# Second expert layer of a decoder on one core: lists, comparisons, row buffer and collection for seven choices per token instead of eight

## The chip, the cores and the metric

The kernel runs on one core of a Trainium2 chip. Its engines are PE (matmuls and weight loads), DVE (vector), ACT (scalar), POOL (here mostly indirect DMAs, rows gathered and scattered by an index) and SP (issues plain DMAs); all DMAs of the core share 16 DMA engines. The metric is the device time of one execution in microseconds (us). Before the change it is 609.53 us, the median of three runs (609.02 to 609.59).

## The reference

Two decoder layers on 1024 tokens (8 batches of 128) of width 256. Each layer has two mixing steps and an expert layer, with a layer norm behind each step. The change touches the expert layer of the second one alone. Of it, this is what is computed (32 experts, top 8, threshold 0.8):

```python
probs = jax.nn.softmax(logits.astype(jnp.float32), axis=-1).astype(logits.dtype)
top_vals, top_idx = jax.lax.top_k(probs, TOP_K)
renorm = top_vals / jnp.clip(jnp.sum(top_vals, axis=-1, keepdims=True), 1e-12)
cum = jnp.cumsum(renorm, axis=-1)
num_keep = jnp.minimum(jnp.sum((cum < THRESHOLD).astype(jnp.int32), axis=-1) + 1, TOP_K)
active = jnp.arange(TOP_K)[None, :] < num_keep[:, None]
rw = top_vals * active.astype(top_vals.dtype)
rw = rw / jnp.clip(jnp.sum(rw, axis=-1, keepdims=True), 1e-12)
...
h = jax.nn.silu(g) * u
return (acc + h @ w_d.T * ce[:, None], None)
```

An expert is kept while the sum of the weights before it, normalized over all eight, is below 0.8. The weights come in falling order.

## The kernel before

The kernel has six stages in a row: two mixing steps and the expert layer e0 (64 experts, top 6, width 88), then the same with e1 (32 experts, top 8, width 96). Each engine has one instruction stream, written out by hand, and the streams meet by semaphores. An object `Experts` holds the sizes and buffers of one expert layer; `K` is the number of choices per token, `NT` the number of token tiles (for e1 32 experts and 8 extra tiles = 40). The functions from `load_pair` to `credits_pool` serve both layers.

Stage 6 (e1) goes like this.

- **Choice** (`stage6_dve`): the top eight logits of each token and their indices, softmax, the rule of 0.8, a mask over the 32 experts. `rank_pe` counts, by matmuls with triangular matrices, how many tokens before this one chose the same expert; `code_dve` packs expert, extra tile and rank of each choice into one number. L1836 to L1845 take the numbers apart again: `tile` (which token tile) and `place_of` (which of its 128 places), [P, B, K] in half precision.
- **Lists.** L1872 compares `tile` with a table of tile numbers: 128 x (8 batches x 40 tiles x K) flags. ACT multiplies them by the token's number (`name_act`, L937). `places_dve` (L944) compares, per batch, the places with a table of 128 place numbers, 128 x (128 x K), into one of two buffers; it waits until the list matmuls of two batches before are through. `lists_pe` (L974) adds, with K matmuls per batch, place by tile, into one bank: the token that stands at each place of each tile. `lists_dve` (L958 to L962) turns that into the index list. In all these arrays K is the innermost dimension.
- **Round.** POOL fetches the rows of a tile by the list (`fetch`, L997) and sends the weighted results to `y_rows` in HBM (`send`, L1003), at row k x 1024 + token for the k-th choice; empty places go to spare rows behind K x 1024. PE turns each tile, multiplies it up and down; SP loads weights; DVE multiplies by the share. 40 fetches and 40 sends; e0 has 64 of each.
- **Collection.** When all sends have landed, SP reads per batch the K rows of each token (`gather_sp`, L1142) into `back`, one DMA for each batch; two batches share a semaphore. `halve` (L1162) adds the upper half of the K rows to the lower on DVE, `gather_pe` (L1149, L1153) sums the rest with X on PE by identity matmuls, and a layer norm and the stores of the output follow per batch.
- **Clearing.** Since rows of choices that aren't kept are never sent but are read, `clear_sp` (L825, L827) writes zeros to the K x 1024 rows of e1 at the start of the kernel. DVE waits for it in stage 2 (L627), POOL in stage 3 (L1477).
- **Tables.** `tables_act` (L889, L890) makes the two comparison tables, for e1 at the end of stage 4.

SP's queue at the end of stage 6: weight loads of the round, a wait for all sends, eight collection DMAs, eight output stores, each behind a wait for its batch.

Of the kernel before, what the change touches and what calls it, by code (L numbers as in the profile page):

```python
# [18 lines left out]
B = 8  # L19
# [35 lines left out]
def build_program(nc, ins, out):  # L55
    with ExitStack() as ctx:
# [633 lines left out]
        class Experts:  # L690

            def __init__(self, name, region, experts, top, width, gated, extra, w_gate, w_up, w_down, earlier):
# [10 lines left out]
                E, K, im, nk, NT = self.E, self.K, self.im, self.nk, self.NT  # L703
# [118 lines left out]
        def clear_sp(sp):  # L822

            sp.wait_ge(zero_set, 1)
            sp.dma_start(rows[T:T + P, :], acc[:, 0:2, :].rearrange("p b d -> p (b d)")[:, 0:ROW]).then_inc(cleared, 16)  # L825
            for k in range(e1.K):
                sp.dma_start(e1.y_rows[k * T:(k + 1) * T, :].rearrange("(t p) d -> p t d", p=P),  # L827
                             acc[:, 0:1, :].broadcast_to([P, B, D])).then_inc(cleared, 16)

        CLEARED = 16 * 9  # L830
# [56 lines left out]
        def tables_act(act, m):  # L887

            act.activation(m.places_k[:, :, :], iota[:, 0:P, None].broadcast_to([P, P, m.K]), ACT.Copy).then_inc(m.s["tables"], 1)  # L889
            act.activation(m.tiles_k[:, :, :], iota[:, 1:m.NT + 1, None].broadcast_to([P, m.NT, m.K]), ACT.Copy  # L890
                           ).then_inc(m.s["tables"], 1)
# [48 lines left out]
        def places_dve(dve, m, r, place):  # L940

            for b in range(B):
                dve.wait_ge(m.s["places_listed"], r * B + (b + 1))
                dve.tensor_tensor(m.place[:, b % 2, :, :], m.places_k[:, :, :],  # L944
                                  place[:, b, None, :].broadcast_to([P, P, m.K]), ALU.is_equal).then_inc(m.s["places_made"], 1)

        def homes_dve(dve, chain, m):

            chain.link(dve.scalar_tensor_tensor(out=m.tag[:, :, 2, :], in0=tokens[:, :, None].broadcast_to([P, B, 8]), scalar=-1.0,
                                                in1=kth[:, None, :].broadcast_to([P, B, 8]), op0=ALU.add, op1=ALU.add))  # L950
            chain.link(dve.tensor_scalar(m.spare[:, :], iota[:, 0:m.NT], float(P), float(m.K * T - 1), ALU.mult, ALU.add))
            chain.link(dve.tensor_scalar(m.spare[:, :], m.spare[:, :], tokens[:, 0:1], None, ALU.add))
# [12 lines left out]
        def lists_pe(pe, m, r):  # L965

            for b in range(B):
                if m.extra:
                    pe.wait_ge(m.s["named"], r * B + (b + 1))
                else:  # L970
                    pe.wait_ge(m.s["named"], b + 1)
                pe.wait_ge(m.s["places_made"], r * B + (b + 1))
                for k in range(m.K):
                    mm = pe.matmul(bank[6][:, 0:m.NT], m.place[:, b % 2, :, k], m.named[:, b, :, k],  # L974
                                   start=(b == 0 and k == 0), stop=(b == B - 1 and k == m.K - 1))
                mm.then_inc(m.s["places_listed"], 1)
# [162 lines left out]
        def gather_sp(sp, m, batches):  # L1139

            for b in batches:
                sp.dma_start(m.back[:, b, :, :], m.y_rows[0:m.K * T, :].rearrange("(k t p) d -> p t k d", k=m.K, p=P)[:, b, :, :]  # L1142
                             ).then_inc(m.returned[b // 2], 16)

        def gather_pe(pe, n, m, b, rest):
# [5 lines left out]
            half = m.K // 2  # L1151
# [4 lines left out]
        def norm_all_dve(dve, chain, n, m, transposed, meanwhile=None):  # L1156

            def halve(b):
                if b % 2 == 0:
                    dve.wait_ge(m.returned[b // 2], 32)  # L1160
                half = m.K // 2
                dve.tensor_tensor(m.back[:, b, 0:half, :], m.back[:, b, 0:half, :], m.back[:, b, half:m.K, :], ALU.add  # L1162
# [626 lines left out]
        def stage6_dve(dve, chain):  # L1789

            m = e1
            E, K, NT = m.E, m.K, m.NT
# [43 lines left out]
            chain.link(dve.tensor_copy(whole, m.code8[:, :, :]))  # L1836
# [204 lines left out]
```

## Time and profile before

| | |
|---|---|
| median of three runs | 609.53 us (609.02 to 609.59) |
| profiled execution | 607.87 us, its span 606.1 us |
| PE busy | 453.8 us (75%) |
| DVE busy | 329.8 us (54%) |
| POOL busy | 317.1 us (52%) |
| ACT busy | 149.3 us (25%) |
| bytes moved by DMA | 102.55 MB, 169 GB/s over the span |
| second expert layer: first fetch, last send issued | 456.75, 560.30 us |
| collection of e1: first issue, last landing | 563.07, 589.65 us |

The busy shares are averages over stages that have different limits. For one stage the chain of work that ended last is read: at each step back from the last instruction to what released it, or to the instruction before it on its engine. In rows of the chain, "DMA out<-in" is the time from a DMA's issue until it landed, "SPq" an issue on SP's queue, and "issue" a time in which the engine waited for nothing that the profile shows. PEclk is the TensorE clock that was granted, 1.00 for 2.4 GHz and 0.50 for 1.2 GHz.

### The profile page before, as it was taken

What the parts mean: (1) busy time and instruction counts of PE and PEld (TensorE: products, weight loads), DVE (VectorE), ACT (ScalarE), POOL (GpSimd) and SP (SyncE); (2) the same over time, 40 slices, a digit from 0 to 9 for tenths busy, and PEclk for the clock granted to TensorE, in tenths of its full rate; (3) what the DMA queues carried; (4) which work ended last, traced back from release to release, by engine and by line L of the source; (5) the groups of instructions that cost most, each with busy time, mean ns of one, the idle gap of its engine ahead of it and who ended that gap; (6) DMA issues with size and microseconds to landing.
All of it is one profiled execution on the core that took longest, in us unless ns stands there. A gap on an engine that the chain in (4) does not pass through costs nothing.

```text
span 606.1 us, 10131 instructions
## 1 busy us (share of the span) xinstructions
PE 453.8 (75%) x3052; PEld 354.7 (59%) x3052; DVE 329.8 (54%) x1052; ACT 149.3 (25%) x384; POOL 317.1 (52%) x369
## 2 busy tenths in 40 slices
PE   3999989871369999999799668967335777566282
PEld 1656744361259888898787554645335766455162
DVE  4547879978504343343243556768673444443163
ACT  5322040021313333343333011143042222221000
POOL 7995620040177777777774133633005777777042
PEclk9999989996569999999989778998556889998597
DMA  8991010022958888889972940002053778673891
GB/s 286 356 383 39 1 52 1 1 98 59 271 145 249 265 256 252 260 258 254 282 216 78 338 151 2 1 2 69 8 156 93 221 244 238 215 224 102 279 317 44
DMA packets 63112, 102.55 MB, mean 169 GB/s; under 512 B 9985, under 2 KB 43745, under 8 KB 62945
## 3 DMA queue, kind: packets, MB, share of 16 engines
q1 hardware_dynamic: 52576, 73.52, 39.4%
q0 software_dynamic: 10496, 28.56, 15.4%
q8 instruction: 19, 0.31, 0.2%
q14 instruction: 21, 0.16, 0.1%
HBM read 76.54 MB, written 25.51 MB: 168 GB/s over the span
## 4 chain that ended last, share of the span: by engine, by line
PE 51%; DVE 15%; DMA 11%; POOL 8%; issue 7%; SPq 4%; ACT 1%; DVEq 0%; POOLq 0%; ACTq 0%
PE bank L1038 11%; PE bank L1046 9%; PE bank L577 5%; DMA arena<-token_rows,arena 5%; DMA arena<-e_y_rows 4%; PE bank L288 4%; POOL e_y_rows L1003 3%; PE bank L1027 3%; SPq L1142 3%; POOL arena L997 3%; PE bank L576 2%; PE bank L1545 2%; DMA e_y_rows<-arena 2%; PE bank L1430 2%; DVE stats L190 2%
## 5 line engine op out<-in xcount | busy, mean ns | idle before, releaser
L997 POOL DMA_INDIRECT arena<-token_rows,arena x104 | 100.9, 970 | 98.6 <-DVE arena L962 65.5
L1003 POOL DMA_INDIRECT e_y_rows<-arena x104 | 102.7, 988 | 34.8 <-issue 29.9
L1038 PE MATMUL bank<-arena 128*88 128x128 f32 (+1 forms) x832 | 115.1, 283 | 0.2
L1038 PEld LDWEIGHTS bank<-arena 128*88 128x88 f32 (+1 forms) x832 | 102.5, 167 | 1.3 <-ACT arena L1069 1.0
L1046 PE MATMUL bank<-arena 88*128 88x256 f32 (+1 forms) x336 | 92.7, 390 | 3.9 <-DVE arena L1120 3.7
L196 POOL TENSOR_SCALAR veps<-mv 128x1 f32<-128x1 f32 x48 | 18.2, 379 | 113.6 <-DVE mv L191 113.4
L1069 ACT ACTIVATE arena<-bank 128x256 f32<-128x256 f32 x104 | 40.0, 384 | 132.9 <-PE bank L1027 132.7
L1027 PE MATMUL bank<-ident,arena 128*128 128x128 f32 x208 | 42.5, 289 | 39.1 <-DMA arena<-token_rows,arena 39.1
L1119 DVE TENSOR_TENSOR arena<-arena 128x1 int32<-128x1 f32 x104 | 16.9, 163 | 94.0 <-PE bank L1046 72.8
L1046 PEld LDWEIGHTS bank<-arena 88*128 88x128 f32 (+1 forms) x336 | 57.4, 196 | 8.2 <-issue 3.9
L1027 PEld LDWEIGHTS bank<-ident,arena 128*128 128x128 f32 x208 | 29.5, 149 | 53.1 <-issue 23.6
L1153 PE MATMUL bank<-arena,ident 128*128 128x256 f32 x112 | 32.2, 434 | 23.5 <-DVE arena L1162 23.5
L1120 DVE TENSOR_SCALAR arena<-bank,arena 128x256 f32<-128x256 f32 x104 | 49.6, 477 | 0.0
L1077 ACT ACTIVATE arena<-bank 88x256 f32<-88x256 f32 (+1 forms) x104 | 35.3, 339 | 54.5 <-PE bank L1038 54.5
L558 POOL TENSOR_TENSOR arena<-arena 128x512 f32<-128x512 f32 x32 | 42.7, 1382 | 9.8 <-PE bank L288 6.1
L1153 PEld LDWEIGHTS bank<-arena,ident 128*128 128x128 f32 x112 | 24.3, 221 | 29.3 <-DVE arena L1162 25.1
L1098 DVE TENSOR_TENSOR arena<-bank,arena 96x128 f32<-96x128 f32 x40 | 11.5, 288 | 50.4 <-ACT arena L1077 42.1
L577 PE MATMUL bank<-arena 128*128 128x512 f32 x64 | 31.4, 608 | 1.6 <-DVE arena L641 1.6
L288 PE MATMUL bank<-arena 128*128 128x512 f32 x48 | 24.8, 657 | 9.1 <-DVE arena L444 9.1
L197 POOL TENSOR_TENSOR rstd<-veps,minus_half 128x1 f32<-128x1 f32 x48 | 28.5, 594 | 4.0
L1162 DVE TENSOR_TENSOR arena<-arena 128x768 f32<-128x768 f32 (+1 forms) x16 | 17.0, 1075 | 24.5 <-DMA arena<-e_y_rows 24.5
L455 DVE TENSOR_TENSOR arena<-bank,arena 128x512 f32<-128x512 f32 x32 | 19.9, 682 | 18.5 <-PE bank L300 15.1
(229 smaller groups left out, 715.1 us busy)
## 6 DMA issues: line engine op xcount, KB each, us to landing
arena<-in_up_dram SPq DMA_DIRECT2D x32, 352.0 KB
arena<-in_down_dram SPq DMA_DIRECT2D x32, 352.0 KB
e_y_rows<-acc SPq DMA_DIRECT2D x8, 1024.0 KB, 10.8
arena<-e_y_rows SPq DMA_DIRECT2D x8, 1024.0 KB, 11.8
arena<-e_y_rows SPq DMA_DIRECT2D x8, 768.0 KB, 9.9
arena<-in_up_dram SPq DMA_DIRECT2D x16, 384.0 KB
arena<-in_down_dram SPq DMA_DIRECT2D x16, 192.0 KB
arena<-in_filters_dram SPq DMA_DIRECT2D x1, 2048.0 KB, 12.5
```

The costliest lines, as they stand in the source:

```text
L288: mm = pe.matmul(dst[:, :], w, xT0[:, d, at], start=(d == 0), stop=(d == DH - 1))
L558: pool.tensor_tensor(products(h)[:, d, :].rearrange("p (b j i) -> p b j i", b=B, j=CJ), rows[:, :, :, None].broadcast_to([P, B, CJ, CJ]), ...
L577: pe.matmul(bank[u % 4][:, :], toep[:, h, 0:P], products(h)[:, d, :], start=not d, stop=True).then_inc(convolved, 1)
L997: pool.indirect_dma_start(out=m.xg[:, x % m.span, :], out_offset=None, in_=rows, in_offset=bass.IndirectOffsetOnAxis(ap=m.list[:, x:x + 1] ...
L1003: pool.indirect_dma_start(out=m.y_rows, out_offset=bass.IndirectOffsetOnAxis(ap=m.home[:, x % SLOTS:x % SLOTS + 1], axis=0), in_=m.y[:, x ...
L1027: mm = pe.transpose(bank[x % 2][:, d * P:(d + 1) * P], m.xg[:, x % m.span, d * P:(d + 1) * P], ident[:, :])
L1038: mm = pe.matmul(bank[2 + x % 2][0:m.im, i * P:(i + 1) * P], m.ring_up[:, x % SLOTS, c0:c0 + m.im], m.xgT[:, x % 2, d, :], start=(d == 0), ...
L1046: mm = pe.matmul(bank[4 + x % 2][:, 0:D], m.hid[0:m.im, x % 2, t * P:(t + 1) * P], m.ring_dn[0:m.im, x % SLOTS, t * D:(t + 1) * D], start= ...
L1069: act.activation(m.xgT[:, x % 2, :, :].rearrange("p d t -> p (d t)"), bank[x % 2][:, 0:DH * P], ACT.Copy).then_inc(m.s["tiles_copied"], 1)
L1077: act.activation(m.act[0:m.im, x % 2, :], bank[2 + x % 2][0:m.im, 0:w], ACT.Silu).then_inc(m.s["silu_done"], 1)
L1120: dve.tensor_scalar(m.y[:, x % SLOTS, :], bank[4 + x % 2][:, 0:D], m.share[:, x % 2, 0:1], None, ALU.mult).then_inc(m.s["y_copied"], 1)
L1153: mm = pe.matmul(bank[2 + b % 4][:, 0:D], ident[:, :], m.back[:, b, k, :], start=False, stop=(k == half - 1))
```

## The change

For the second expert layer a number `used` is set to 7 (for the first it stays 6), and all arrays and loops behind the choice take it: the lists, the comparison tables and comparisons, the list matmuls, the rows of `y_rows` with their spare rows and clearing, and the collection. The choice itself, the weights and the tags of a token keep eight entries. `halve` adds the last three of seven rows to the first three, and `gather_pe` sums four.

```diff
-                E, K, im, nk, NT = self.E, self.K, self.im, self.nk, self.NT
+                E, im, nk, NT = self.E, self.im, self.nk, self.NT
+
+                self.used = K = top - 1 if extra else top
...
-            for k in range(e1.K):
+            for k in range(e1.used):
                 sp.dma_start(e1.y_rows[k * T:(k + 1) * T, :].rearrange("(t p) d -> p t d", p=P),
                              acc[:, 0:1, :].broadcast_to([P, B, D])).then_inc(cleared, 16)
 
-        CLEARED = 16 * 9
+        CLEARED = 16 * 8
...
-            act.activation(m.places_k[:, :, :], iota[:, 0:P, None].broadcast_to([P, P, m.K]), ACT.Copy).then_inc(m.s["tables"], 1)
+            act.activation(m.places_k[:, :, :], iota[:, 0:P, None].broadcast_to([P, P, m.used]), ACT.Copy).then_inc(m.s["tables"], 1)
...
-                                  place[:, b, None, :].broadcast_to([P, P, m.K]), ALU.is_equal).then_inc(m.s["places_made"], 1)
+                                  place[:, b, None, :].broadcast_to([P, P, m.used]), ALU.is_equal).then_inc(m.s["places_made"], 1)
...
-            chain.link(dve.tensor_scalar(m.spare[:, :], iota[:, 0:m.NT], float(P), float(m.K * T - 1), ALU.mult, ALU.add))
+            chain.link(dve.tensor_scalar(m.spare[:, :], iota[:, 0:m.NT], float(P), float(m.used * T - 1), ALU.mult, ALU.add))
...
-                for k in range(m.K):
+                for k in range(m.used):
                     mm = pe.matmul(bank[6][:, 0:m.NT], m.place[:, b % 2, :, k], m.named[:, b, :, k],
...
-                sp.dma_start(m.back[:, b, :, :], m.y_rows[0:m.K * T, :].rearrange("(k t p) d -> p t k d", k=m.K, p=P)[:, b, :, :]
+                sp.dma_start(m.back[:, b, :, :], m.y_rows[0:m.used * T, :].rearrange("(k t p) d -> p t k d", k=m.used, p=P)[:, b, :, :]
...
-            half = m.K // 2
+            half = m.used - m.used // 2
             for k in range(half):
                 mm = pe.matmul(bank[2 + b % 4][:, 0:D], ident[:, :], m.back[:, b, k, :], start=False, stop=(k == half - 1))
...
-                half = m.K // 2
-                dve.tensor_tensor(m.back[:, b, 0:half, :], m.back[:, b, 0:half, :], m.back[:, b, half:m.K, :], ALU.add
+                half = m.used // 2
+                dve.tensor_tensor(m.back[:, b, 0:half, :], m.back[:, b, 0:half, :], m.back[:, b, m.used - half:m.used, :], ALU.add
...
-            E, K, NT = m.E, m.K, m.NT
+            E, K, NT = m.E, m.used, m.NT
...
-            chain.link(dve.tensor_copy(whole, m.code8[:, :, :]))
+            chain.link(dve.tensor_copy(whole, m.code8[:, :, 0:K]))
```

## Rows read from the trace of the kernel before

**Rows 1.** The page's chain that ended last: shares of the span, by line.

```profile
PE bank L1038 11%; PE bank L1046 9%; PE bank L577 5%; DMA arena<-token_rows,arena 5%; DMA arena<-e_y_rows 4%; PE bank L288 4%; POOL e_y_rows L1003 3%; PE bank L1027 3%; SPq L1142 3%; POOL arena L997 3%; PE bank L576 2%; PE bank L1545 2%; DMA e_y_rows<-arena 2%; PE bank L1430 2%; DVE stats L190 2%
```

**Rows 2.** That chain in order of time, the end: start, us, what.

```profile
560.30 2.42 DMA e_y_rows<-arena
...
577.31 12.34 DMA arena<-e_y_rows
...
589.67 1.24 DVE arena L1162
...
590.96 2.00 PE bank L1153 x8
...
593.38 1.74 PE bank L1153 x8
```

**Rows 3.** Busy time by stretches, both collections: length, engines, PEclk, DMA share, GB/s.

```profile
341.00:345.00 4.00, 4.00 (x12) 3.17 (x11) 1.54 (x4) 0.00 (x0) 0.94 (x2) 0.52 1.07 370
...
350.00:354.00 4.00, 0.00 (x0) 0.00 (x0) 1.29 (x2) 0.00 (x0) 0.00 (x0) 0.71 1.10 348
...
577.30:583.80 6.50, 6.31 (x30) 5.22 (x28) 3.96 (x7) 0.00 (x0) 4.04 (x6) 1.00 1.10 348
...
585.00:590.00 5.00, 4.58 (x20) 3.68 (x20) 3.45 (x9) 0.00 (x0) 2.46 (x4) 1.00 0.98 316
```

**Rows 4.** Timeline of DVE, third landing: start, us, operation [idle before <- releaser].

```profile
583.84 1.23 DVE L1162 TENSOR_TENSOR arena<-arena 128x1024 f32<-128x1024 f32 x1 [2.13 <-DMA arena<-e_y_rows]
```

**Rows 5.** Groups of DVE by form, first and second layer: busy us, mean ns.

```profile
L1162 DVE TENSOR_TENSOR arena<-arena 128x768 f32<-128x768 f32 x8 | 7.4, 938 | 6.1 <-DMA arena<-e_y_rows 6.1
...
L1393 DVE TENSOR_TENSOR arena<-arena 128x3072 f16<-128x3072 f16 x1 | 1.8, 1759 | 0.0
...
L944 DVE TENSOR_TENSOR arena<-arena 128x768 f16<-128x768 f16 x8 | 4.3, 559 | 2.0 <-issue 1.1 <-PE bank L974 0.9
...
L944 DVE TENSOR_TENSOR arena<-arena 128x1024 f16<-128x1024 f16 x8 | 5.2, 691 | 1.1 <-PE bank L974 1.1
...
L1836 DVE CAST arena<-arena 128x64 int32<-128x64 f32 x1 | 0.2, 195 | 0.0
```

**Rows 6.** The chain in order of time, list stage of the second layer.

```profile
446.43 1.50 DVE arena L1872
...
451.19 0.70 DVE arena L944
...
452.88 0.70 DVE arena L944
...
453.72 1.44 PE bank L974 x16
...
456.75 1.10 POOL arena L997
...
462.33 2.02 PE bank L1038 x8
```

**Rows 7.** Timeline of DVE, list stage of the first layer (six choices).

```profile
156.72 1.10 DVE L944 TENSOR_TENSOR arena<-arena 128x768 f16<-128x768 f16 x2 [0.35 <-PE bank L974]
...
158.10 1.11 DVE L944 TENSOR_TENSOR arena<-arena 128x768 f16<-128x768 f16 x2 [0.28 <-PE bank L974]
```

**Rows 8.** Groups of POOL in the second layer's round.

```profile
L1003 POOL DMA_INDIRECT e_y_rows<-arena x40 | 39.5, 989 | 12.2 <-issue 11.3 <-DVE arena L1120 0.9
L997 POOL DMA_INDIRECT arena<-token_rows,arena x40 | 38.9, 971 | 49.3 <-DVE arena L962 35.4 <-issue 11.0 <-DVE arena L1120 2.9
```

**Rows 9.** Timeline of POOL, the ninth fetch of that round.

```profile
468.94 0.95 POOL L997 DMA_INDIRECT arena<-token_rows,arena  x1 [2.33 <-DVE arena L1120]
```

**Rows 10.** Timeline: SP's clears, DVE behind its wait for them, ACT behind the tables.

```profile
20.98 20.27 SPq L827 DMA_DIRECT2D e_y_rows<-acc  x8
...
80.66 0.69 DVE L641 TENSOR_TENSOR arena<-bank,xTh 128x512 f32<-128x512 f32 x1 [3.69 <-ACT xTl L610]
...
397.77 1.09 ACT L1586 ACTIVATE arena<-bank 128x512 f32<-128x512 f32 x2 [10.13 <-PE bank L213]
```

More of the change, by code:

```diff
@@ L887, in tables_act @@
         def tables_act(act, m):
-            act.activation(m.places_k[:, :, :], iota[:, 0:P, None].broadcast_to([P, P, m.K]), ACT.Copy).then_inc(m.s["tables"], 1)
-            act.activation(m.tiles_k[:, :, :], iota[:, 1:m.NT + 1, None].broadcast_to([P, m.NT, m.K]), ACT.Copy
+            act.activation(m.places_k[:, :, :], iota[:, 0:P, None].broadcast_to([P, P, m.used]), ACT.Copy).then_inc(m.s["tables"], 1)
+            act.activation(m.tiles_k[:, :, :], iota[:, 1:m.NT + 1, None].broadcast_to([P, m.NT, m.used]), ACT.Copy
                            ).then_inc(m.s["tables"], 1)
@@ L972, in lists_pe @@
                 pe.wait_ge(m.s["places_made"], r * B + (b + 1))
-                for k in range(m.K):
+                for k in range(m.used):
                     mm = pe.matmul(bank[6][:, 0:m.NT], m.place[:, b % 2, :, k], m.named[:, b, :, k],
-                                   start=(b == 0 and k == 0), stop=(b == B - 1 and k == m.K - 1))
+                                   start=(b == 0 and k == 0), stop=(b == B - 1 and k == m.used - 1))
                 mm.then_inc(m.s["places_listed"], 1)
```

## The prediction

> **What bounds the kernel now.** I read the chain of work that ended last first, by line, to see which parts of the touched code lie on it [rows 1]: the collection of the second layer's rows (DMA arena<-e_y_rows, together with the same step of the first layer) has 4% of the span, its issues at L1142 3%. Then the chain in order of time at the very end [rows 2]. The reader is to see that nothing but that collection fills the 27 us behind the last send: it lands 2.42 us after 560.30, the wait on DMA ends at 589.65, and behind it stand one halving add (L1162, 1.24 us), the sums of two batches on PE (2.00 and 1.74 us, with one more matmul between them) and a short normalization. The table by stretches says what the collection is limited by: 348 GB/s with the DMA share at its top, in the second layer and, with six rows per token, in the first [rows 3]. DVE waits for DMA in it (2.13 us before the third pair of batches), so it is bound by bytes, not by the adds [rows 4].
>
> Then the chain of the list stage, 446.43 to 456.75 [rows 6]. The comparisons L944 have two buffers, so comparison b+2 waits for the list matmuls of batch b: a pair of batches costs one comparison and one batch of matmuls in a row (451.19 to 452.88 = 1.69 us), neither DVE nor PE being full. The 2560 flags of L1872 lie in front of that, the first fetch of POOL behind it.
>
> **The round between the two** is bound by POOL: 40 fetches and 40 sends of 971 and 989 ns, each with some 0.30 us of issue behind it, make 102.4 us; POOL starts at 456.75 and its last send is over at 561.27, 104.5 us; nearly all the rest is one wait of 2.33 us for the first tiles' outputs, which itself hangs on the first fetch [rows 6, 8, 9]. So what the list stage saves, the round passes on whole.
>
> **The change part by part.**
>
> *Collection, bytes.* Eight DMAs of 1024 KB become eight of 896 KB (7 rows of 1 KB for each of 128 partitions and 8 batches). 8 x 128 x 1 KB = 1.05 MB fewer at 348 GB/s [rows 3] = 3.0 us. All of it is on the path: the chain ends on the last pair's landing. The reads of the first layer, whose rows are 6 KB in a partition, ran at the same 348 GB/s, so 7 KB per partition has no reason to be slower. Bounds: at the 370 and 316 GB/s of single stretches [rows 3] it would be 2.8 and 3.3 us.
> Is something else late next? A pair would land each 5.3 us in place of 6.1. PE's sums stay at four matmuls and one for the rest per batch, since the middle, seventh row is not halved but summed alone: five of 0.435 us (1.74 / 4 [rows 2]), some 4.4 us per pair. DVE had 2.13 us idle in front of the third pair and works 0.6 us less per pair. Both stay under 5.3 us, so the landings stay last.
>
> *Collection, halving.* The add goes from 128x1024 to 128x768 f32. The first layer's form took 0.938 us [rows 5] against 1.24. Of eight, only the one behind the last landing counts; the next one runs beside PE's sums of the batch in front. 1.24 - 0.93 = 0.3 us.
>
> *List stage, flags.* L1872 goes from 2560 to 2240 elements. The same operation in the first layer took 1.76 us for 3072 [rows 5], so (1.76 - 1.50) / 512 = 0.51 ns per element, and 320 fewer save 0.17 us, on the path [rows 6].
>
> *List stage, comparisons and matmuls.* L944 goes from 1024 to 896 elements: by 691 ns for 1024 and 559 for 768 [rows 5], 0.07 us each. A batch has seven matmuls for eight, 1.44 / 16 = 0.09 us less [rows 6]. On the path stand four comparisons (one in front of each pair) and, of the matmuls, batches 0, 2 and 4 in the cycles and 6 and 7 at the end: 4 x 0.07 + 5 x 0.09 = 0.73 us. The first layer, six choices, gives the check: its pairs follow at 1.38 us [rows 7], eight at 1.69, so seven near 1.53, and 3 x 0.16 + 0.25 comes to the same.
> ACT's naming (320 to 280 elements) stays ahead of PE. It is hidden by the cycle above, and uncovered it would be shorter, not longer.
>
> *Small DVE steps in front.* Ten operations on 64 values (L1836 to L1845) come down to 56, of 195 ns and the like [rows 5]. At 1.2 ns per element, the dearest slope found here (below), that is 0.1 us, and if their length is all start-up nothing; I take 0.05. That the copy L1836 now skips every eighth column costs nothing that the first layer, which skips two of eight, shows.
>
> *Clearing the row buffer.* One 1 MB store of eight goes, at the start. The stores are issued from 20.98 to 41.25 us; the first who waits for them is DVE in front of 80.66, and that one's row names ACT as what it waited for [rows 10]. Nothing on SP's queue behind them is due before 77 us. Worth nothing, and if DVE were to meet it early, still nothing, since it can only end sooner.
>
> *Tables.* L889 and L890 on ACT get shorter by about an eighth (0.2 us). ACT's next work waits 10.13 us for PE [rows 10]. Nothing.
>
> *Waits and order.* No wait is added, none moved; per queue the same instructions stand in the same order, one DMA of SP's and eight matmuls fewer. The send addresses change, their number doesn't.
>
> Sum: 3.0 + 0.3 + 0.17 + 0.73 + 0.05 = 4.25 us. The profiled execution has 607.87 us (span 606.1 and 1.8 around it) and becomes 603.6; the median of the three runs is 609.53, 1.66 above the profiled one, and I take the same saving off it: **605.3 us**.
>
> **What the trace doesn't show: rows of seven.** No half-precision operand in the trace has rows of odd length. With eight and with six choices DVE's comparison ran at 0.52 ns per element [rows 5]. With seven, the row that is read again and again (the places of a batch, the tiles) has 14 bytes, and in every other batch starts 2 bytes past a multiple of 4. Bound below: nothing, as summed. Bound above: one element at a time, as the f32 add of two operands goes, (1.24 - 0.93) / 256 = 1.2 ns per element [rows 2, 5]. I take the lower end, because the two half-precision rows are the same operation with the same repeated operand, and six choices already made rows that end off an 8-byte boundary without cost; the upper end is a rival below. Between them lies that a pair of elements doesn't cross a row's end: then each row of seven costs as one of eight, flags and comparisons save nothing, and 0.45 us of the sum is lost (605.8).
> PE reads weights and data at a step of 14 bytes for 16. From the pairs' cycles, (1.38 - 0.56 - 0.16) / 6 and (1.69 - 0.69 - 0.16) / 8, a list matmul costs 0.11 us at 12 bytes and 0.105 at 16 [rows 5 to 7], so I take no change.
>
> **The rivals.**
>
> *A. As summed:* 605.3, own range 603.9 to 606.9. The range is from the bounds of the collection (0.3 us either way), the 0.45 above, and up to 1 us either way for how the fetches of the round meet the weight loads.
>
> *B. Starts off a 4-byte boundary lose the double rate.* Four of eight comparisons (odd batches) would take 896 x 1.2 = 1.08 us for 0.62. The pair's cycle is then 1.08 + 0.14 + 0.74 + 0.02 = 1.98 us for 1.69. Three cycles 0.9 us longer, the first and last parts and the flags 0.25 shorter and the last comparison 0.3 longer: list stage +0.95. With the collection's 3.3 the time is 607.2. For it speaks only that no row excludes it. The Trainium skill has this rule: in "Advanced Engine Details and Errata", section "2x-1p Requirements", the start address must be 4-byte aligned for two 16-bit elements per cycle. The same skill says the opposite in "Vector Engine (DVE) Microarchitecture Reference", section 5.1: alignment makes no difference, and with two sources a pair may span two rows of odd length. No row of this trace decides between the pages; by the first the time is B's, by the second A's.
>
> *C. Odd rows lose the double rate everywhere.* Flags 2240 x 1.2 = 2.7 us for 1.50, and DVE alone bounds the stage with 8 comparisons of 1.03 us start to start: from 449.0 it ends at 457.2, the last seven matmuls at 458.0 where 455.2 stands now, +2.8 us. Against the 3.35 us of the rest: 609.0, no change that can be told.
>
> *D. The collection doesn't shrink with its bytes,* because something between landings paces it. Against it: 348 GB/s in every stretch and DVE waiting. It leaves 0.95 + 0.3: 608.3.
>
> *E. Slower: PE pays for the 14-byte step.* All 56 list matmuls are in a row on PE once they are slow. The nearest dearer row is the f32 matmul of the first tile, 2.02 / 8 = 0.25 us [rows 6]; 56 x 0.25 = 14.0 us for the 6.5 that PE's part of the stage takes now. +7.5 - 0.3 - 3.3 = +3.9: 613.4. It decides from 0.20 us per matmul (56 x 0.20 - 6.5 - 3.6 = 1.1 us slower), twice what they cost with either even step.
>
> *F. The change doesn't do what it says,* if an eighth choice were ever kept. The weights fall in order and are normalized over eight, so after seven the sum is at least 7/8, above 0.8. Excluded by arithmetic, no chance.
>
> **How the numbers follow.** A 0.75, B 0.06, C 0.07, D 0.06, E 0.06. The range of 603.8 to 607.8 holds A with a margin and B, and leaves out C, D and E, 0.19 together. What a measurement of this kernel can tell from no change is about 0.2%, 1.2 us. D stands on that bound, so a third of it counts as faster. Faster by more: A, B and that third, 0.83. Within: C and the rest of D, 0.11. Slower: E, 0.06.
>
> **What would show it.** Of the profile after: landings of pairs 5.3 us apart at 348 GB/s, and the last 3.0 us nearer to the end of the sends; L1162 of 128x768 at 0.93 us; L944 near 0.62 us in all eight batches (B: odd ones near 1.1; C: all), L1872 near 1.32, pairs of list batches 1.53 us apart, POOL's first fetch 0.95 us earlier and its round still 104.5 us long. The prediction is wrong if L944 or L974 has another price per element, if the round's length moves by more than 1 us, or if PE's clock in the sums of the collection, full from 577.3 on [rows 3], comes up later, since at half of it two batches at the end would cost 4 us more.

## The result and the profile after

| | before | after |
|---|---|---|
| median of the runs made side by side | 608.56 us (16 runs, 606.8 to 609.68) | 603.54 us (16 runs, 601.55 to 609.25) |
| profiled execution | 607.87 us, span 606.1 | 602.57 us, span 600.8 |
| first flag (L1872, now L1874) to POOL's first fetch | 10.32 us | 9.60 us |
| POOL's round, first fetch to start of the last send | 103.54 us | 103.54 us |
| collection, first issue to start of the last pair's halving add | 26.60 us | 23.89 us |
| from there to the end of the last normalization | 7.66 us | 7.39 us |

The ratio after / before is 0.9917, with an interval of 0.9899 to 0.9935: 4.0 to 6.1 us less. The forecast was 605.3 us with a range of 603.8 to 607.8; the time is 0.3 us under the range. The three runs of 609.02 to 609.59 us, from which the forecast started, are among the sixteen of before.

From `Experts` on, all line numbers of the kernel after are two higher. First the ends of the touched stages, in the chain that ended last (start, us, what). The list stage, for [rows 6]:

```profile
444.85 1.50 DVE arena L1874
...
449.26 0.70 DVE arena L946
...
450.10 0.66 PE bank L976 x7
...
450.78 0.70 DVE arena L946
...
451.62 1.25 PE bank L976 x14
...
454.45 1.10 POOL arena L999
```

The end of the span, for [rows 2]:

```profile
557.99 2.42 DMA e_y_rows<-arena
...
572.93 11.69 DMA arena<-e_y_rows
...
584.64 0.97 DVE arena L1164
...
585.66 2.00 PE bank L1155 x8
587.65 0.43 PE bank L1151 x2
588.08 1.74 PE bank L1155 x8
```

The last halving starts 26.65 us behind the start of 557.99, where it was 29.37 us behind 560.30. A pair of list batches takes 1.52 us (449.26 to 450.78) for 1.69. But the 2240 flags of L1874 take 1.50 us, as 2560 did, and L946 with 896 elements takes 0.70 us, as 1024 did. The groups of the list stage (busy us, mean ns | idle before, releaser) show it of all eight batches, for [rows 5]:

```profile
L946 DVE TENSOR_TENSOR arena<-arena 128x896 f16<-128x896 f16 x8 | 5.2, 687 | 0.7 <-PE bank L976 0.7
...
L976 PE MATMUL bank<-arena 128*128 128x40 f16 x56 | 4.9, 246 | 11.6 <-DVE arena L946 11.3 <-ACT arena L939 0.3
...
L976 PEld LDWEIGHTS bank<-arena 128*128 128x128 f16 x56 | 3.9, 141 | 12.6 <-ACT arena L939 11.7 <-issue 0.4
...
L1874 DVE TENSOR_TENSOR arena<-arena 128x2240 f16<-128x2240 f16 x1 | 1.5, 1491 | 1.0 <-DVE arena L1847 1.0
```

687 ns against 691: nothing gained on DVE. The whole gain of the stage is PE's. A batch of eight matmuls took 0.82 or 0.83 us and one of seven takes 0.65 or 0.66; two batches in a row took 1.44 and take 1.25. The mean weight load fell from 151 to 141 ns. Within a batch, behind its first two, a matmul starts 0.080 us after the one in front in before and 0.068 us in after. All these prices are at the lower clock: PEclk is 0.50 in the whole list stage of both kernels, and in that of every profile below (here after; length, PE, PEld, DVE, ACT, POOL busy, PEclk, DMA share, GB/s):

```profile
444.85:454.45 9.60, 4.95 (x56) 3.90 (x56) 8.03 (x16) 4.95 (x10) 0.00 (x1) 0.50 0.38 109
```

The collection by stretches (columns as above), for [rows 3], and DVE at its last two landings, for [rows 4]:

```profile
575.30:580.30 5.00, 5.00 (x25) 4.42 (x24) 3.39 (x7) 0.00 (x0) 2.28 (x5) 1.00 1.10 350
```

```profile
579.43 0.96 DVE L1164 TENSOR_TENSOR arena<-arena 128x768 f32<-128x768 f32 x1 [0.48 <-DMA arena<-e_y_rows]
...
584.64 0.96 DVE L1164 TENSOR_TENSOR arena<-arena 128x768 f32<-128x768 f32 x1 [1.38 <-DMA arena<-e_y_rows]
```

Fewer bytes at 350 GB/s, where it was 348; DVE still waits for the landings, the last two 5.2 us apart. There is less room than before: PE is busy in all of the 5.00 us, and DVE's wait in front of the third pair fell from 2.13 to 0.48 us.

**Where the 5.3 us between the two profiles are.** By the table, 0.72 us in the list stage, 2.71 us in the collection and 0.27 us behind it, 3.70 us together. The small steps in front of the flags (start of L1836 or L1838 to start of the flags) went from 3.22 to 3.17 us. The other 1.6 us lie in front of them: the flags start at 444.85 for 446.43, though nothing that the change touches lies on the path there, apart from the 0.05 us of the small steps. What differs is PE's clock. A stretch of 4 us, about 7 us behind the last halving of the first layer, for before and after (columns as above):

```profile
368.10:372.10 4.00, 4.00 (x14) 1.64 (x15) 0.69 (x1) 0.60 (x1) 0.00 (x0) 0.58 0.05 8
```

```profile
368.30:372.30 4.00, 4.00 (x26) 2.47 (x27) 1.47 (x3) 0.73 (x2) 0.00 (x0) 1.00 0.05 8
```

At 0.58 PE gets 14 matmuls done, at 1.00 it gets 26. Whether that belongs to the change is asked below.

### The profile page after: what moved, and what is told of

The parts are those of the page before. It is cut to its first block and busy times, and to the rows that moved or that the text cites. A ratio compares the mean times of both kernels' runs of the same rounds, so it can differ in the third digit from the quotient of the medians.

```text
span 600.8 us, 10114 instructions
## 1 busy us (share of the span) xinstructions
PE 453.2 (75%) x3044; PEld 355.0 (59%) x3044; DVE 326.6 (54%) x1052; ACT 148.9 (25%) x384; POOL 315.9 (53%) x369
## 5 line engine op out<-in xcount | busy, mean ns | idle before, releaser
L1155 PE MATMUL bank<-arena,ident 128*128 128x256 f32 x112 | 33.5, 449 | 19.9 <-DVE arena L1164 19.9
L1155 PEld LDWEIGHTS bank<-arena,ident 128*128 128x128 f32 x112 | 25.6, 232 | 25.7 <-DVE arena L1164 21.1
L1108 DVE SCALAR_TENSOR_TENSOR arena<-arena,iota 128x16 f32<-128x16 f32 x96 | 21.9, 229 | 11.3 <-DMA arena<-token_rows,arena 9.9
```

What stands on the lines that cost most here:

```text
L1155: mm = pe.matmul(bank[2 + b % 4][:, 0:D], ident[:, :], m.back[:, b, k, :], start=False, stop=(k == half - 1))
```

## The experiments

All times are medians; "before" beside them is the kernel before on the same chip, between the same runs.

### The two kernels again

No edit. This asks how far the same kernel moves.

> The kernel before, unchanged, against itself. Theory 1 (the profile of before had PE's clock at 0.50 from 368.4 to 372.1 us, in the first matmuls of the second layer's projections, and after had it at 1.00; that is 1.5 of the 5.3 us between the two profiles and it is chance, not the change): ratio 1.000, the times spread over 2 to 3 us, and where a profile shows the clock at 1.00 in that stretch its span is some 1.5 us shorter than 606.1. Theory 2 (the difference in front of the list stage comes from the change): the stretch from 368 to 372 is at 0.50 again here.

> The changed kernel, unchanged. Theory 1: 3.8 us less than before from the touched stages (collection 3.0, list stage 0.8), ratio 0.9938 within its interval, and a profile may show either clock from 368 to 372. Theory 2: 5.0 us less (0.9917), with the clock at 1.00 there again.

> The changed kernel once more beside the two, for the ratio: 0.9935 with 3.8 us from the touched stages; the collection 23.9 us, the list stage 9.6, the tail 7.39, whatever the clock does in front.

| | this | before beside it | ratio, interval | span of the profile |
|---|---|---|---|---|
| before_again | 607.79 | 607.91 | 0.9992, 0.9967 to 1.0017 | 610.9 |
| after_again | 604.58 | 607.91 | 0.9925, 0.9896 to 0.9953 | 603.9 |
| after_third | 604.19 | 608.74 | 0.9928, 0.9897 to 0.9959 | 599.7 |

The single runs of before_again go from 605.82 to 612.73 us, wider than the 2 to 3 us expected; its profile is of the slowest of them, that of after_third of its second fastest. In after_again both theories' ratios, 0.9938 and 0.9917, lie in the interval, so the ratio doesn't choose between them. The touched stages of after_third are 9.63, 24.10 and 7.39 us, close to the 9.6, 23.9 and 7.39 expected.

The spans of one and the same kernel lie as far apart as 599.7 and 603.9 us (after) or 606.1 and 610.9 us (before). The same stretch behind the first layer, of after_again and after_third:

```profile
367.50:371.50 4.00, 4.00 (x13) 1.85 (x14) 0.69 (x1) 0.60 (x1) 0.00 (x0) 0.57 0.05 8
```

```profile
364.80:368.80 4.00, 4.00 (x13) 1.64 (x14) 0.69 (x1) 0.60 (x1) 0.00 (x0) 0.57 0.05 8
```

The changed kernel has the clock of 0.57 there in both, so the change does not bring the 1.00 of its first profile every time. With the lower level there the way from the first layer's last halving to the flags is 85.8 us in after_third and 86.1 in before_again; with the full one it is 83.5 us in after. Over the profiles of this study (row_widths, which adds work there, left out) it lies between 83.5 and 86.0 us with the seven-row collection and between 84.0 and 86.1 with eight rows.

This stretch is not the largest source of the spread. Of the 4.2 us between the spans of after_again and after_third, only 0.2 lie in it and 1.5 in the round of the second layer; 2.8 lie before the first layer's first fetch, which starts at 164.16 us in the one and at 161.39 in the other. Over all thirteen profiles that fetch starts between 161.4 and 166.9 us; before alone has 163.4 and 166.9, after alone 161.4 to 164.4. No run here shows the reason.

Another place is the ninth fetch of the round, for [rows 9]. POOL of after and of after_again:

```profile
466.62 0.94 POOL L999 DMA_INDIRECT arena<-token_rows,arena  x1 [2.31 <-DVE arena L1122]
```

```profile
469.72 0.94 POOL L999 DMA_INDIRECT arena<-token_rows,arena  x1 [3.73 <-DVE arena L1122]
```

and PE in 2 us of the round's first tiles, 7.0 us behind the first fetch in both:

```profile
461.45:463.45 2.00, 2.00 (x16) 1.90 (x15) 0.69 (x3) 0.83 (x3) 1.39 (x3) 0.85 0.39 117
```

```profile
463.12:465.12 2.00, 2.00 (x11) 2.00 (x11) 0.69 (x3) 0.66 (x2) 1.39 (x3) 0.50 0.44 121
```

When the clock rises later in the first tiles, POOL waits 1.4 us longer for their outputs and the round is 104.9 us long for 103.5. before (103.54) and before_again (105.33) show the same two lengths. split_four, with 0.50 in the same 2 us, has 104.2 us, so the two values are not the only ones. 0.50 and 1.00 are the clock's two levels, 1.2 and 2.4 GHz, and 0.85 is a stretch that holds both. Ahead of the first tiles PE had been idle for 5.9 us in after, and had done nothing but list matmuls since the flags.

### The collection alone

From the kernel before: only the row buffer's reads and the halving carry seven.

```
-  self.back = ...(name + "_back", [P, B, K, D])
+  self.back = ...(name + "_back", [P, B, 7 if extra else K, D])
...
-  sp.dma_start(m.back[:, b, :, :], m.y_rows[0:m.K * T, :]...(k=m.K, p=P)...
+  n = 7 if m.extra else m.K
+  sp.dma_start(m.back[:, b, :, :], m.y_rows[0:n * T, :]...(k=n, p=P)...
...
-  half = m.K // 2
-  dve.tensor_tensor(m.back[:, b, 0:half, :], ..., m.back[:, b, half:m.K, :], ALU.add
+  half, n = (3, 7) if m.extra else (m.K // 2, m.K)
+  dve.tensor_tensor(m.back[:, b, 0:half, :], ..., m.back[:, b, n - half:n, :], ALU.add
```

> Only the collection reads seven rows (lists, comparisons, matmuls, row numbers and clears stay at eight). Theory 1: collection from the first issue to the last landing 26.6 -> 23.9 us, halving add 1.23 -> 0.96, together 3.0 us less than before, ratio 0.9951; list stage as before (pairs of batches 1.69 us). Rival: the shorter collection is worth nothing by itself because something else is late behind it: ratio 1.000.

605.38 us against 607.91, ratio 0.9951 (0.9919 to 0.9983). The end of its chain:

```profile
557.78 2.42 DMA e_y_rows<-arena
...
572.79 11.83 DMA arena<-e_y_rows
...
584.65 0.97 DVE arena L1163
```

Its list stage is that of before (10.28 us), its collection 24.1 us, the part behind it 7.39 us. The collection's saving stands without the lists: the ratio that was expected is the one measured, and the rival's 1.000 lies outside the interval.

### The lists alone

From the kernel after: row buffer, clears, reads and halving go back to eight.

```
-  self.back = ...(name + "_back", [P, B, K, D])
-  self.y_rows = nc.dram_tensor(..., [K * T + NT * P, D], F32).ap()
+  self.back = ...(name + "_back", [P, B, top, D])
+  self.y_rows = nc.dram_tensor(..., [top * T + NT * P, D], F32).ap()
...
-  half = m.used // 2
-  dve.tensor_tensor(..., m.back[:, b, m.used - half:m.used, :], ALU.add
+  half = m.K // 2
+  dve.tensor_tensor(..., m.back[:, b, half:m.K, :], ALU.add
```

> Lists, comparisons, list matmuls for seven; the collection, row numbers and clears stay at eight. Theory 1: 0.8 us less than before, ratio 0.9987, all of it from PE (a list matmul 0.067 us after the one in front for 0.080, and seven for eight), with the comparison still at 0.69 us. Theory 2: the 1.5 us in front of the list stage show here too, 2.3 us less, ratio 0.996.

608.25 us against 607.91, ratio 0.9998 (0.9973 to 1.0022): by the medians no difference, by the interval at most 1.6 us. The stage itself is shorter by what after shows, 9.62 us:

```profile
443.46 1.50 DVE arena L1874
...
449.40 0.71 DVE arena L946
...
450.25 1.25 PE bank L976 x14
...
453.07 1.10 POOL arena L999
```

Its collection is 27.0 us. 0.7 us of 608 is 0.0012 in the ratio, inside the interval, so the stage's length and not the median tells it here. The 0.996 of Theory 2, by which the time in front of the list stage would be saved by the lists too, lies outside.

### Rows of different widths on DVE

From the kernel after, ten comparisons put in front of the list stage, each a table run in rows of `w` against one row that is read again and again (their results are overwritten). This measures the disputed cost by itself.

```
+  def rows_of(w, n, at):
+      return (to[:, 0:w * n]..., table[:, 0:w * n]...,
+              row[:, None, at:at + w].broadcast_to([P, n, w]), ALU.is_equal)
+  chain.link(dve.tensor_tensor(*rows_of(7, 128, 0)))
+  ...  (7,128,7) (8,112,0) (8,112,7) (14,64,0) (6,128,0) (5,128,0) (3,128,0) (4,128,0)
+  chain.link(dve.tensor_tensor(to[:, :], table[:, :], table[:, :], ALU.is_equal))
```

> The changed kernel with ten more comparisons on DVE in front of the list stage, of the same operation (half precision, is_equal, a row read again and again), so that the disputed cost stands by itself; the time of the kernel is longer by some 6 us and says nothing. Theory P (a pair of elements doesn't cross the end of a row, so a row of seven costs as one of eight): 128 rows of 7: 0.69 us at either start (even or odd place); 112 rows of 8, 64 rows of 14 and one run of 896, the same number of elements: 0.62; 128 rows of 6: 0.56, of 5: 0.56, of 4: 0.42, of 3: 0.42. Theory S (the start off a 4-byte boundary costs): 7 from an odd place and 8 from an odd place dearer than from an even one. Theory N (length alone, 0.69 is for another reason): all forms of 896 elements alike, rows of 5 at 0.49 and of 3 at 0.36.

One run, 611.07 us with 608.77 for before. The timeline of DVE, in the order of the list above:

```profile
446.04 0.69 DVE L1857 TENSOR_TENSOR arena<-arena 128x896 f16<-128x896 f16 x1
446.76 0.69 DVE L1858 TENSOR_TENSOR arena<-arena 128x896 f16<-128x896 f16 x1
447.49 0.63 DVE L1859 TENSOR_TENSOR arena<-arena 128x896 f16<-128x896 f16 x1
448.15 0.74 DVE L1860 TENSOR_TENSOR arena<-arena 128x896 f16<-128x896 f16 x1
448.93 0.62 DVE L1861 TENSOR_TENSOR arena<-arena 128x896 f16<-128x896 f16 x1
449.59 0.56 DVE L1862 TENSOR_TENSOR arena<-arena 128x768 f16<-128x768 f16 x1
450.18 0.56 DVE L1863 TENSOR_TENSOR arena<-arena 128x640 f16<-128x640 f16 x1
450.77 0.42 DVE L1864 TENSOR_TENSOR arena<-arena 128x384 f16<-128x384 f16 x1
451.23 0.42 DVE L1865 TENSOR_TENSOR arena<-arena 128x512 f16<-128x512 f16 x1
451.69 0.63 DVE L1866 TENSOR_TENSOR arena<-arena 128x896 f16<-128x896 f16 x1
```

Six of the ten have the same 896 elements. They take 0.69 us in rows of seven, and 0.62 or 0.63 in rows of eight from an even place, in rows of fourteen or in one run. Rows of five cost as rows of six (0.56), rows of three as rows of four (0.42). So an odd row is charged as the next even one, and the double rate stays: 896 elements at the rate of the f32 add would have been 1.08 us. Rows of eight that begin 2 bytes past a multiple of 4 take 0.74, while rows of seven take 0.69 from either start. Theory P gives nine of the ten; the tenth, the 0.74, it had at 0.62. S has that one right and the rows of seven wrong, and N is out.

All ten fit one count: the 4-byte words that a row of the repeated operand touches, times the rows. Seven values touch four words from either start, 512 in all, 0.69; eight touch four (448, 0.63), or five from the odd start (560, 0.74); six and five touch three (384, 0.56); four and three touch two (256, 0.42). From 256 to 512 words it is 0.27 us, 1.05 ns a word, on 0.16 us of start. The flags fit too: 320 rows of eight and 320 rows of seven both touch 1280 words, which gives 1.50 us, and both took 1.49. The count is a fit and not a mechanism shown. Rows of seven, five and three of the table and the output touch as many words as those of the repeated operand, so only the 0.74 points at the latter; and the count leaves out the output, whose rows cost 0.08 us more when they have a gap (next experiment). The Trainium skill, "Advanced Engine Details and Errata", section "2x-1p Requirements", wants a 4-byte aligned start for the double rate; the 0.69 at both starts speaks against it, and so does the 0.74, which is far from 1.08. The Trainium skill, "Vector Engine (DVE) Microarchitecture Reference", section 5.1, says of the performance modes that alignment makes no difference and that with two sources a pair may span two rows of odd length. The double rate did stay from an odd start, as it says; but the time was not the same, 0.74 against 0.63, and the 0.69 against 0.63 doesn't fit pairs that span two rows, for an operand whose row is repeated.

### A step of 16 bytes with seven choices

From the kernel after: seven choices per token, kept at the pitch of eight, so that PE reads weights and data at a step of 16 bytes.

```
-  self.named = region(name + "_named", [P, B, NT, K], F16)
-  self.place = region(name + "_place", [P, 2, P, K], F16)
+  self.named = region(name + "_named", [P, B, NT, top], F16)[:, :, :, 0:K]
+  self.place = region(name + "_place", [P, 2, P, top], F16)[:, :, :, 0:K]
```

> The changed kernel with the two arrays that PE reads (comparisons and named flags) at a pitch of eight elements, of which seven are used: the step of weights and data is 16 bytes for 14. Theory L (PE's load of half-precision weights pays for the step): a list matmul 0.080 us behind the one in front and the weight load record 0.146 us, as in the kernel before, and the list stage 0.3 to 0.5 us longer than after's. Rival (the faster matmul of after is from something else, the clock or fewer of them): 0.067 and 0.132 us as in after. DVE's comparison 0.69 us in both.

604.29 us against 608.77, ratio 0.9922 (0.9891 to 0.9953). The groups of its list stage (busy us, mean ns | idle before, releaser):

```profile
L946 DVE TENSOR_TENSOR arena<-arena 128x896 f16<-128x896 f16 x8 | 5.8, 769 | 0.7 <-PE bank L976 0.7
...
L976 PE MATMUL bank<-arena 128*128 128x40 f16 x56 | 5.7, 260 | 11.6 <-DVE arena L946 11.6
...
L976 PEld LDWEIGHTS bank<-arena 128*128 128x128 f16 x56 | 4.5, 154 | 12.6 <-ACT arena L939 11.3 <-issue 1.0
```

The stage is 10.33 us long again, 0.7 us more than after's where 0.3 to 0.5 were expected. Both parts are dearer than in after: a batch of seven matmuls 0.73 us for 0.66, a comparison 0.77 for 0.69. A matmul starts 0.081 us after the one in front, as with eight choices (0.080), for 0.068 in after; that is Theory L. So half of what PE gains per batch in the change is the step and not the number: 0.82 us for eight at 16 bytes, 0.73 for seven at 16, 0.65 for seven at 14. The comparison was expected to stay at 0.69 us. Its two inputs are unchanged and only its output has rows with a gap now, so the 0.08 us is put down to that; the first comparison, which runs before any list matmul, has it in part (0.73 us for 0.68). It adds to the stage's loss. The steps of weights and of data were changed together.

The Trainium skill, "Advanced Engine Details and Errata", section "Memory Cachelines", says that SBUF has lines of 16 bytes and that an access to another line each time pays. At 16 bytes every step goes to another line, at 14 one step in eight stays in its line. By that rule the trace agrees in direction, 0.73 against 0.66; that this is the mechanism no run here shows.

### All eight clears

From the kernel after: the spare eighth store of the row buffer is back.

```
-  for k in range(e1.used):
+  for k in range(e1.K):
...
-  CLEARED = 16 * 8
+  CLEARED = 16 * 9
```

> The changed kernel, but the clearing at the start writes all eight parts of the row buffer (one store of 1 MB more). Theory 1 (the clears are hidden): same time as after, ratio to before 0.993; the clears are over near 50 us, 30 us before anyone waits for them. Rival (the store that is gone is what makes the front part faster): 1.5 us slower than after, ratio 0.995 or above.

603.83 us against 608.77, ratio 0.9909 (0.9882 to 0.9937); the rival's 0.995 lies outside the interval. Against after no loss can be seen, though the medians would not show a few tenths of a us. The timeline, for [rows 10]:

```profile
20.87 20.24 SPq L829 DMA_DIRECT2D e_y_rows<-acc  x8
...
80.56 0.69 DVE L641 TENSOR_TENSOR arena<-bank,xTh 128x512 f32<-128x512 f32 x1 [3.69 <-ACT xTl L610]
```

### Four buffers for the places

From the kernel after. If DVE may run four batches ahead, the pair cycle is gone.

```
-  self.place = region(name + "_place", [P, 2, P, K], F16)
+  self.buffers = 4 if extra else 2
+  self.place = region(name + "_place", [P, self.buffers, P, K], F16)
...
-  m.place[:, b % 2, ...]
+  m.place[:, b % m.buffers, ...]
...
-  dve.wait_ge(m.s["places_listed"], r * B + (B + 2))
+  dve.wait_ge(m.s["places_listed"], r * B + (B + m.buffers))
...
+  sp.sem_inc(m.s["places_listed"], m.buffers)
```

> The changed kernel with four comparison buffers for two in the second layer, so that comparison b+2 doesn't wait for the list matmuls of batch b. If the cycle of one comparison and one batch of matmuls (1.52 us for a pair) sets the pace, it falls to DVE's own, 2 x 0.62 = 1.24 to 1.28 us, and the list stage ends 0.6 to 0.8 us earlier. If PE or ACT set it, it stays.

602.79 us against 608.77, ratio 0.9893 (0.9844 to 0.9943). Its chain:

```profile
446.89 0.69 DVE arena L947
...
447.71 4.86 PE bank L977 x56
...
454.16 1.10 POOL arena L1000
```

and its comparisons, from the timeline of DVE:

```profile
446.89 4.89 DVE L947 TENSOR_TENSOR arena<-arena 128x896 f16<-128x896 f16 x8
```

The stage is 8.68 us, 0.93 less than after, a little more than the 0.6 to 0.8 expected. The ratio is from four runs only and its interval holds that of the change (0.9917) too; the stage's length tells it. That confirms the reading of the cycle: it was one comparison and one batch of matmuls in turn that set the pace. Now it is DVE alone, as expected. The eight comparisons start 0.60 us apart, and so do the batches of matmuls; the matmuls of a batch start 0.068 us apart, but the first of the next one 0.21 us after the last of the one before. The chain's one piece of 4.86 us hides these waits of PE. In after the second batch of a pair waits for its comparison in the same way, so the 1.25 us of the last two batches are paced in part by DVE.

### A wait for each batch in the collection

From the kernel after: each batch's read has a semaphore of its own (for four of them one that the first layer has done with), so that DVE doesn't wait for a pair.

```
-  ).then_inc(m.returned[b // 2], 16)
+  ).then_inc(m.returned[b if m.extra else b // 2][0], 16)
...
-  if b % 2 == 0:
-      dve.wait_ge(m.returned[b // 2], 32)
+  if m.extra:
+      dve.wait_ge(m.returned[b][0], m.returned[b][1] + 16)
+  elif b % 2 == 0:
+      dve.wait_ge(m.returned[b // 2][0], 32)
```

> The changed kernel, but each batch of the second layer's collection has its own semaphore (two batches share one before), so that the halving add of batch 6 and its sums can start when its own DMA has landed and not with that of batch 7. If the last landing sets the end, behind it stand then one halving add (0.93 us) and one batch of sums (1.74 us and the matmul for the rest before it) in place of an add and two batches of sums: the tail from the last landing to the last normalization falls from 7.39 to some 5 us, 2 to 2.5 us less than after; ratio to before near 0.989. If PE was late anyway (4.4 us of sums per pair against landings 5.2 us apart) it gains less.

602.95 us against 608.74, ratio 0.9905 (0.9868 to 0.9941). The end of its chain:

```profile
575.13 11.84 DMA arena<-e_y_rows
...
586.99 0.97 DVE arena L1168
...
588.00 2.01 PE bank L1157 x8
```

Behind the last landing stands one batch's sum, not two. From the first issue to the end of the last normalization it is 29.16 us for 31.28 in after, 2.1 us less, nearly all of it behind the last landing (5.24 us for 7.39). The medians give 1.2 us under after_third, and the intervals overlap.

### Both together

> Both: own semaphores per batch and four comparison buffers. The two stages don't touch, so the gains add: list stage 8.7 us for 9.6, tail some 5 us for 7.4; 3 us less than after, ratio to before 0.987.

The two edits above in one kernel. 600.97 us against 608.74, ratio 0.9872 (0.9823 to 0.9921), with after_third at 604.19 beside it. The stages add up: list stage 8.68 us, collection with its end 29.36 us. By the medians it is 3.2 us under the change, by the stages 0.9 + 1.9 = 2.8; the two intervals overlap by 0.0024. Its median is the lowest of this study, but its interval overlaps those of the two edits alone; that the gains add is told by the stages.

```profile
446.12 4.86 PE bank L979 x56
...
583.69 0.97 DVE arena L1169
```

## Why the prediction was right or wrong

**Collection, bytes: right, a little large.** Summed 3.0 us at 348 GB/s. The mean of three profiles with eight rows is 26.8 us (26.60, 26.86, 27.0), of seven with seven rows read in pairs 24.0 us (23.89 to 24.15): 2.8 us, at 350 GB/s. An eighth, row_widths, has 23.4 us; why is not known. D (the collection doesn't shrink) is out, by collect_only too.

**Collection, halving: right.** 0.3 us summed, 7.66 to 7.39 = 0.27 measured.

**Flags and comparisons: wrong.** 0.17 + 4 x 0.07 = 0.45 us were summed, nothing came: L1874 took 1.50 us and not 1.32, L946 0.69 and not 0.62. These were signs that the prediction itself had named. The step that failed is "What the trace doesn't show: rows of seven", where I took the lower bound because the six-choice rows were the same operation. Six is even, and evenness was what decided. The case between the bounds, "a pair of elements doesn't cross a row's end", is near what the runs show, and row_widths gives a count that fits all its forms. B and C are out: L946 takes 0.69 us in odd batches as in even ones. The fault of B was to take the start for what counts: in row_widths it cost only the rows of eight, which touch one more word from an odd place, and 0.11 us of 0.63 and not the double rate.

**List matmuls: right in sign, too small.** 5 x 0.09 = 0.45 us were summed. Measured are 3 x 0.17 in the cycles (0.82 to 0.65 for a batch) and 0.19 in the last two batches (1.44 to 1.25), 0.70 us. Half of it is the step of 14 bytes, which I had held to cost what 16 did, since 12 bytes seemed to come to 0.11 us per matmul. That estimate came by subtraction from the first layer's cycle, whose list matmuls are of 128x64 for 128x40 here, and the subtraction left the other width out of account. It also put the length of a batch's last matmul on all of them: behind the first two of a batch the trace of before has 0.092 us from one start to the next at 12 bytes and 64 columns, and 0.080 at 16 bytes and 40, not 0.11 and 0.105. No run has 12 bytes at 40 columns. E (PE pays for 14 bytes) is out with the opposite sign.

The two errors, 0.45 us too much and 0.25 too little, cancel in part: the list stage was forecast at 0.90 with the flags, and gives 0.70 us. That the pairs of batches follow at 1.52 us where 1.53 was forecast is luck: 0.07 of DVE and 0.09 of PE were summed, and it was nothing of DVE and 0.17 of PE.

**Small steps, clears, tables: right.** 0.05 us came as 0.05; clear8 shows no worth of the eighth store, and excludes one of 1.5 us.

**The round passes the saving on: right, as far as it can be seen.** 103.54 us in both profiles, and 103.4 to 105.3 us in the others. Whether it is nearer 103.5 or 105 goes with when PE's clock rises in the first tiles, and both lengths occur in both kernels. The 1.4 us of wait at the ninth fetch are twice what the list stage saves, so a change of that stage alone, as in lists_only, is not to be told by medians of a dozen runs.

**The sum.** The touched stages give 0.05 + 0.70 + 2.8 + 0.27 = 3.8 us where 4.25 were summed. By them alone the ratio would be 1 - 3.8 / 608.5 = 0.9937; by the forecast it was 605.3 / 609.53 = 0.9930. The three comparisons of the change gave 0.9917, 0.9925 and 0.9928. The forecast ratio lies in all three intervals, the 0.9937 in two of them and 0.0002 above the first.

**Why the time fell under the range.** The step that failed is the base of the sum: the saving was taken off 609.53, the median of three runs, and the range (under A and in "How the numbers follow") had terms for the prices of the edits and for fetches that meet weight loads, but none for the level of the kernel itself. Beside the change the kernel before had 608.56 over 16 runs, and 607.91, 608.77 and 608.74 in the later comparisons; the three first runs, within 0.6 us of each other, lay 1 us above. 608.56 - 4.25 would have been 604.3, in the range. Of the 1.76 us between 605.3 and 603.54, 0.97 are this base, and 0.77 are that 5.02 us were measured where 4.25 were summed; the edits' prices erred the other way, by 0.45 us. The profiled execution at 607.87, a fourth value and 1.2 us below the lowest of the three, was a sign that three runs were too few. The trace also had one place where such a spread comes from, the 0.58 of PE's clock in stretches where PE is busy all the time, and a range with a term for it would have reached 1.8 us lower (85.3 us behind the first layer in before, 83.5 in after) and, for the round that has its short length in the profile, 1.8 us higher. The larger spread, that in front of the first layer's first fetch, one profile could not show.

**What stays open.** 5.0 us were measured by the medians of the first comparison, 3.3 and 4.6 us in the later ones; the stages give 3.8. The stages' 3.8 us lie inside the later two intervals and just outside the first, so 1.2 of the 5.0 us have no place in the touched stages and no shown cause. Whether the change makes the fuller clock in the stretch behind the first layer any more frequent can't be told from single profiles: of ten profiles with the seven-row collection four had 1.00 there (after, collect_only, clear8, row_widths) and six 0.57 to 0.66; the three with eight rows had 0.57, 0.58 and 0.66.

## What to carry to other kernels

Count an f16 comparison on DVE by the rows it is made of, not by its elements alone: a row of seven cost as one of eight, so the cut from eight to seven saved on PE (one matmul per batch, and the narrower step), in bytes and in the f32 halving add, and nothing in the comparisons. Price an edit against the stretch that it touches, and give the range a term of its own for what the untouched stretches do from run to run. Where two stages end on a pair (two buffers, one wait for two transfers), the granularity was worth about as much as the eighth of the work that was cut: 0.9 us for 0.7 in the lists, 2.1 us for 3.1 in the collection.

## What of the hardware was not expected

- The half-precision comparison with a repeated row went by the 4-byte words that each row of it touches: 1.05 ns per word and 0.16 us of start, from 256 words (0.42 us) to 560 (0.74 us). With a gap of one element in each output row it took 0.77 us for 0.69.
- The weight loads of the list matmuls were cheaper at a step of 14 bytes than at 16: mean 141 ns for 154, 0.068 us for 0.081 from one matmul to the next, and 0.66 us for 0.73 for a batch of seven, all at a granted clock of 0.50.
- The granted clock in one and the same stretch of the same kernel was 0.57 in two profiles and 1.00 in another, 13 or 14 matmuls in 4 us against 26; the way from the first layer's last halving to the second's flags went from 83.5 to 86.1 us. The part before the first layer's first fetch moved more, 161.4 to 166.9 us, for no reason shown.
